# Loads, gathers and statistics put in another order in a graph-attention and expert-layer kernel

## The chip, the cores and the metric

The kernel runs on one core of a Trainium2 chip. The metric is the device time of one execution in microseconds (us). A profiled execution gives the trace: which instruction ran when on TensorE (PE; its weight loads are PEld), VectorE (DVE), ScalarE (ACT), GpSimd (POOL), and which DMAs SyncE (SP) and the others issued.

## What is computed

A graph-attention layer over 6,250 nodes with 256 features (8 heads of 32) and 100,000 edges sorted by destination, followed by a top-1 expert layer (8 experts, hidden size 1,024). Each with a layer norm ahead of it and a residual.

```python
xn = layernorm(x)
h = (xn @ W).reshape(N, H, C)
alpha = leaky_relu(a_src[src] + a_dst[dst], 0.2)
ex = exp(alpha - segment_max(alpha, dst)[dst])
attn = ex / (segment_sum(ex, dst)[dst] + 1e-16)
out = segment_sum(h[src] * attn[:, :, None], dst).reshape(N, 256) + bias + xn
x1 = x + layernorm(elu(out)) * ln_scale + ln_bias
# expert layer: softmax gate, first-come places in 8 buffers of fixed capacity
y_tok = ybuf[idx, pos] * (prob * kept)    # ybuf = relu(buf @ w1 + b1) @ w2 + b2
return x1 + y_tok
```

## The kernel before, in words

The program is written out by hand: each engine has its own instruction list, and semaphores alone order them. It has four blocks. At the end of a block every engine waits for every other one before the next block begins.

**Block one** (lines 170 to 523) normalises the 49 tiles of 128 nodes and projects them. SyncE loads `x` in five chunks (4, 10, 12, 12 and 11 tiles, list `starts`) right after the weights, then stores each projected tile `hrow` (132 KB) to the DRAM `table`, one store per tile (L261). `hrow` is a ring of four tiles: ScalarE's `copy_h(t)` (L326, L327) waits until the store of tile t-4 has landed. VectorE normalises the tiles of chunk i and takes, in between, the statistics of chunk i+1 (`stats`, `join`), so before the first tile of chunk i it waits for the load of chunk i+1 (`s_x[i + 1]`). ScalarE takes the square root for chunk i+1 (`deviation`) at a fixed tile. TensorE turns each tile (two transposes) and projects it (four matmuls). Once, at tile `SUMT`, it sums the edge counts that VectorE's `edge_counts` prepared at t == 3. After its last tile VectorE works out the schedule of the edge loop; GpSimd writes that to DRAM and reads it back in six DMAs (L296 to L301).

**Block two** (lines 526 to 1067) is the edge loop: 196 windows of 512 edges, handled in 82 batches of three steps. GpSimd gathers the table rows of each window with four indirect DMAs (784 in all, L663) into `G`, a ring of twelve windows. It may start window w from 4 on when `landed` has reached w-3, and from 12 on when `freed` has reached w-11. Both are given by SyncE, which goes through the windows in groups of three (list below): it first issues the edge loads due in the group (`load_edges`, three DMAs each, L624), then waits for each window's gathers, raises `landed`, and from the eleventh window on waits for the batch that used the oldest window and raises `freed`. ScalarE's `take_asrc` (L687) waits for `landed`. Before the loop ScalarE clears `acc` (L744) and VectorE adds the bias to `x`.

```python
for g in range(NG6):
    last = min(NBATCH, 4 * g + 2 if UN * (g + 1) + AHEAD <= RING else g + LEAD + 1)
    while loaded < last:
        load_edges(loaded)
        loaded += 1
```

**Block three** (lines 1086 to 1511) has two passes over 25 pairs of tiles. In the first, VectorE does `average`, `elu` and `stats` per pair (L1380, L1388, L1396), TensorE adds through PSUM, ScalarE takes the exponential (`exp_o`). All along GpSimd adds `ln_bias` to 49 tiles of reloaded `x` (L1225, two operands in SBUF). `HG` is 12: when the statistics of pair 12 are taken, VectorE joins those of the first twelve pairs (`join_stats(1)`, L1356 to L1360, also two operands in SBUF); five pairs later it finishes them (`join_scale(1)`). ScalarE's square root for them, `deviation(1)`, stands after the exponential of pair 16. In the second pass ScalarE normalises (`norm_v`), VectorE scales and adds the residual, TensorE transposes and makes the gate logits. Then the tokens get their places, and GpSimd fetches the first `EARLY` (two) of the four 128-row pieces of the first half-expert before the block ends.

**Block four** (lines 1514 to 1717) runs the expert layer in 16 half-experts of up to 512 rows. TensorE's matmuls fill it almost wholly. GpSimd gathers rows and scatters results; SyncE copies the rows of the residual to the output (L1568) once the late pieces of the first gather have landed.

Of the kernel before, what the change touches and what calls it, by code (L numbers as in the profile page):

```python
# [17 lines left out]
P = 128  # L18
# [9 lines left out]
SUB = 4  # L28
STEP = SUB * P
UN = 3  # L30
# [60 lines left out]
def build(nc, x, ed, srcw, dstp, W, att_s, att_d, bias, ln_s, ln_b, gate_w, gate_b, w1, b1, w2, b2, out):  # L91
# [40 lines left out]
    with ExitStack() as ctx:  # L132
# [31 lines left out]
        s_ei = [sem(f"s_ei{r}") for r in range(ES)]  # L164
        s_etab, s_tabs = sem("s_etab"), sem("s_tabs")
        s_const = sem("s_const")
        gate, gate_sp, gate_pe, gate_act, gate_dve = (sem(n) for n in ("gate", "gate_sp", "gate_pe", "gate_act", "gate_dve"))


        with ExitStack() as c1:  # L170
# [47 lines left out]

            starts = [0, 4, 14, 26, 38, NB]
            chunks = list(zip(starts[:-1], starts[1:]))  # L220
            XCH = len(chunks)
            SUMT = 9
            s_x = [sem1(f"s_x{i}") for i in range(XCH + 1)]
# [27 lines left out]
            @block.sync  # L251
            def _(sp):
                sp.dma_start(Ws, W.rearrange("(k p) d -> p k d", p=P)).then_inc(s_w, 16)
                for i, (t0, t1) in enumerate(chunks):
                    t1 = min(t1, NB - 1)
                    sp.dma_start(x_sb[:, t0:t1, :], x[t0 * P:t1 * P, :].rearrange("(t p) d -> p t d", p=P)).then_inc(s_x[i], 16)
                sp.wait_ge(s_tail0, 1)
                sp.dma_start(x_sb[0:TAIL, NB - 1, :], x[(NB - 1) * P:N, :]).then_inc(s_x[XCH], 16)
                for t in range(NB):
                    sp.wait_ge(s_hr, t + 1)  # L260
                    sp.dma_start(table[t * P:(t + 1) * P, :], hrow[:, t % 4, :]).then_inc(s_tab[t % 4], 16)  # L261
                for i in range(4):
                    sp.wait_ge(s_tab[i], 16 * len(range(i, NB, 4)))

            @block.gpsimd
            def _(pool):
# [25 lines left out]
                def by_batch(k):  # L292
# [8 lines left out]
                pool.dma_start(ntab.rearrange("a (b c) -> a b c", c=RW)[:, :, 0:UN],  # L301
                               listed(4)[:, 0:NG6 * UN].rearrange("a (b u) -> a b u", u=UN)).then_inc(s_tabs, 16)
            @block.scalar
            def _(act):
# [25 lines left out]
                for t in range(NB + 1):  # L330
                    for i in range(XCH - 1):
                        if t == max(chunks[i][0] + 2, chunks[i][1] - 3):
                            deviation(i + 1)
                    if t < NB:
                        copy_xt(t)
                    if t > 0:
                        copy_h(t - 1)
# [37 lines left out]
            def _(dve):  # L375
# [131 lines left out]
                for i, (a, b) in enumerate(chunks):  # L507
# [4 lines left out]
                    for t in range(a, b):  # L512
                        normalise(t)
                        for _ in range(each):
                            if nxt:
                                stats(nxt.pop(0))
                                if not nxt:
                                    join(i + 1)
                        if t == 3:
                            edge_counts()  # L520
# [5 lines left out]
        with ExitStack() as c2:  # L526
# [44 lines left out]

            GS = 4
            s_g = [sem2(f"s_g{r}") for r in range(GS)]
            landed, freed = sem2("landed"), sem2("freed")
# [18 lines left out]

            Gf2 = G[:, :, :].rearrange("p a b -> p (a b)")
            W = x_sb[:, AW:NB, :].rearrange("p t d -> p (t d)")[:, 0:NJ * ROW]
# [18 lines left out]
            def _(sp):  # L614
# [17 lines left out]
                for g in range(NG6):  # L632
                    last = min(NBATCH, 4 * g + 2 if UN * (g + 1) + AHEAD <= RING else g + LEAD + 1)
                    while loaded < last:
# [17 lines left out]
            @block.gpsimd  # L652
            def _(pool):
                for w in range(NWIN):
                    if w >= RING:
                        pool.wait_ge(freed, w - RING + 1)
                        own(pool, gate)
                    elif w >= GS:
                        pool.wait_ge(landed, w - GS + 1)
                        own(pool, gate)  # L660
                    for j in range(SUB):
                        o = (w % RING * SUB + j) * ROW
                        pool.indirect_dma_start(Gf2[:, o:o + ROW], None, table,  # L663
                                                bass.IndirectOffsetOnAxis(srcs[:, w * SUB + j:w * SUB + j + 1], 0)).then_inc(s_g[w % GS], 16)

# [406 lines left out]
        FETCH = 3  # L1072
        EARLY = MT // 2
        oe = KD * F + FC * D
# [11 lines left out]
        with ExitStack() as c3:  # L1086
# [146 lines left out]
            def _(act):  # L1233
# [29 lines left out]
                for g in range(NG):  # L1263
                    exp_o(g)
                    if g == HG + 4:
                        deviation(1)
                AHEAD = 3
# [76 lines left out]
            def _(dve):  # L1344
# [54 lines left out]
                for g in range(NG + 3):  # L1399
# [4 lines left out]
                    if 0 <= g - 3 < NG:  # L1404
                        stats(g - 3)
                    if g - 3 == HG:
                        dve.wait_ge(r_st, HG)
                        join_stats(1, 0, 2 * HG)
                    if g - 3 == HG + 5:
                        join_scale(1, 0, 2 * HG)  # L1410
# [103 lines left out]
        with ExitStack() as c4:  # L1514
# [41 lines left out]
            def _(sp):  # L1556
# [9 lines left out]

                sp.wait_ge(s_xe[0], 16 * (MT - EARLY))
                sp.dma_start(out, rows_d[0:N, 0:D]).then_inc(s_oc, 16)  # L1568
# [179 lines left out]
```

## Time and profile before

| | us |
|---|---|
| median of the runs (1783.4 to 1788.81) | 1784.17 |
| profiled execution | 1786.84 |
| its span in the trace | 1785.1 |
| around the span | 1.74 |
| block one, 0 to the first gather | 89.2 |
| first gather to last gather | 1007.3 |
| rest of block two, to 1139 | 42.6 |
| block three, to 1312 | 173 |
| block four | 473 |

The times of the stages are read from the timeline: starts of the first instructions of a block. VectorE is busy 72% of the span, TensorE 80%, GpSimd 52%, ScalarE 54%; these are averages over stages that have different limits. A timeline row gives the start, the length, the engine, the line, the tiles, the count where several are merged, and in brackets how long the engine was idle before and what ended that.

### The profile page before, as it was taken

The page shows a single profiled execution, that of the slowest core. Times are in us where ns is not written, and L with a number is a line of the kernel's source. Part 1 is how long each engine was busy: PE and PEld are TensorE (multiplying, and loading weights), DVE is VectorE, ACT ScalarE, POOL GpSimd, SP SyncE. Part 2 cuts the span into 40 slices and gives each one's busy share as a digit, 9 for nine tenths or more (in the row PEclk, how much of TensorE's full clock was granted, in tenths as well). Part 3 has the DMA queues.
Part 4 walks back from the last instruction along what each step waited for, and adds up shares of the span by engine and source line. Part 5 has one row for each costly group of instructions (what it writes and reads, how often), then busy time and mean ns, then how long its engine had stood idle before and what let it go on. Part 6 is the DMA issues. An engine that isn't in the chain of part 4 may idle for free. (4 is left out here: it accounts for less than half of the span.)

```text
span 1785.1 us, 43193 instructions
## 1 busy us (share of the span) xinstructions
PE 1425.7 (80%) x11513; PEld 1070.8 (60%) x11513; DVE 1276.9 (72%) x4193; ACT 968.9 (54%) x2680; POOL 933.3 (52%) x994
## 2 busy tenths in 40 slices
PE   5815878778777777887778877868559999999997
PEld 4614666666666666666666665528537666676665
DVE  6445898888888887998888987798725354453534
ACT  3565777777777767777767766326321322213121
POOL 0175777777777777777777774160023332323211
PEclk9957999989899998999898988985579999999999
DMA  6353444444444444444444442422245222203300
GB/s 214 109 148 86 110 109 108 108 108 108 107 110 108 108 108 110 108 109 109 108 108 108 109 109 67 145 91 93 55 134 164 73 71 82 82 30 87 79 0 7
DMA packets 134238, 177.86 MB, mean 100 GB/s; under 512 B 59637, under 2 KB 103392, under 8 KB 133980
## 3 DMA queue, kind: packets, MB, share of 16 engines
q0 software_dynamic: 44352, 120.54, 25.9%
q1 hardware_dynamic: 89180, 55.68, 10.7%
q14 instruction: 108, 0.88, 0.2%
q10 hardware_dynamic: 576, 0.39, 0.1%
q8 instruction: 22, 0.36, 0.1%
HBM read 156.46 MB, written 29.27 MB: 104 GB/s over the span
## 5 line engine op out<-in xcount | busy, mean ns | idle before, releaser
L663 POOL DMA_INDIRECT G<-table,srcs x784 | 757.3, 966 | 254.0 <-issue 196.7
L814 PE MATMUL bank<-x_sb,oh 128*128 128x264 f32 x1968 | 552.9, 430 | 17.6 <-DVE x_sb L1030 15.6
L814 PEld LDWEIGHTS bank<-x_sb,oh 128*128 128x128 f32 x1968 | 392.4, 210 | 106.5 <-issue 34.6
L1030 DVE TENSOR_TENSOR x_sb<-G,bank 128x1024 f32<-128x1024 f32 x246 | 291.9, 1214 | 7.2 <-ACT bank L693 3.7
L1658 ACT ACTIVATE G<-bank,b1s 128x465 f32<-128x465 f32 (+1 forms) x128 | 85.2, 667 | 327.3 <-PE bank L1619 321.5
L725 ACT ACTIVATE dist<-iota_n,drel 128x128 bf16<-128x128 f32 x820 | 248.9, 397 | 0.0
L1587 POOL DMA_INDIRECT out<-ohT,tabs x64 | 67.3, 1051 | 289.9 <-DVE ohT L1715 278.9
L772 PE MATMUL bank<-ident,scm 128*96 128x128 f32 x82 | 26.1, 319 | 151.7 <-ACT scm L687 125.7
L1053 DVE TENSOR_TENSOR acc<-acc,bank 128x264 f32 x246 | 104.9, 426 | 52.1 <-PE bank L814 32.7
L1677 DVE COPY oh<-bank 128x512 f32<-128x512 f32 x32 | 20.7, 686 | 163.7 <-PE bank L1609 163.7
L709 ACT COPY ohT<-bank 128x768 bf16<-128x768 bf16 x164 | 122.8, 802 | 0.9 <-PE bank L783 0.9
L740 ACT CAST oh<-ohT 128x1536 f32<-128x1536 bf16 x82 | 119.4, 1456 | 0.0
L1630 PE MATMUL bank<-acc,G 128*128 128x256 f32 (+1 forms) x512 | 112.6, 381 | 1.6 <-ACT G L1658 0.8
L1630 PE MATMUL bank<-w2f,G 128*128 128x256 f32 (+1 forms) x512 | 112.6, 381 | 0.6
L1619 PE MATMUL bank<-oh,w1f 128*128 128x512 f32 (+1 forms) x256 | 108.5, 583 | 0.8 <-DVE oh L1677 0.8
L772 PEld LDWEIGHTS bank<-ident,scm 128*96 128x96 f32 x82 | 11.0, 134 | 159.8 <-issue 159.0
L687 ACT COPY scm<-G 128x32 f32 x246 | 44.2, 243 | 114.6 <-SPq L54 114.0
L1619 PE MATMUL bank<-oh,acc 128*128 128x512 f32 (+1 forms) x256 | 106.2, 572 | 0.0
L1630 PEld LDWEIGHTS bank<-acc,G 128*128 128x128 f32 (+1 forms) x512 | 94.1, 185 | 19.1 <-issue 2.2
L734 ACT ACTIVATE ohT<-dist 128x1280 bf16<-128x1280 bf16 x82 | 104.2, 1270 | 2.6
L1630 PEld LDWEIGHTS bank<-w2f,G 128*128 128x128 f32 (+1 forms) x512 | 94.1, 185 | 17.5 <-issue 2.0
L763 PEld LDWEIGHTS bank<-dmb,ohT 128*128 128x128 bf16 x2952 | 82.2, 96 | 29.9 <-DVE dmb L954 14.4
(265 smaller groups left out, 2456.7 us busy)
## 6 DMA issues: line engine op xcount, KB each, us to landing
G<-table,srcs POOLq DMA_INDIRECT x784
acc<-in_L_ffn_w SPq DMA_DIRECT2D x8, 1024.0 KB, 7.5
table<-hrow SPq DMA_DIRECT2D x49, 132.0 KB, 1.7
out<-rows_d SPq DMA_DIRECT2D x1, 6250.0 KB
rows_d<-acc SPq DMA_DIRECT2D x6, 1024.0 KB, 4.6
G<-in_x SPq DMA_DIRECT2D x3, 1664.0 KB, 16.9
w1f<-in_L_ffn_w SPq DMA_DIRECT2D x4, 1024.0 KB, 5.2
w2f<-in_L_ffn_w SPq DMA_DIRECT2D x4, 1024.0 KB, 7.9
```

The lines of the kernel that those rows point to most:

```text
L663: pool.indirect_dma_start(Gf2[:, o:o + ROW], None, table, bass.IndirectOffsetOnAxis(srcs[:, w * SUB + j:w * SUB + j + 1], 0)).then_inc(s_g ...
L709: act.copy(ohTb[:, r % 2, half * NH:(half + 1) * NH, :].rearrange("p j e -> p (j e)"), bOHb[half]).then_inc(a_oh, 1)
L725: o = act.activation(dist[:, i, :], iota_n[:, :], ACT.Abs, scale=-1.0, bias=drel[:, r % 2, NJ - NA + i:NJ - NA + i + 1])
L734: act.activation(ohb[:, r % 2, NJ - NA:NJ, :], dist[:, :, :], ACT.Relu, scale=-1.0, bias=1.0).then_inc(a_one, 1)
L740: act.copy(oh[:, r % 2], ohb[:, r % 2]).then_inc(a_f32, 1)
L763: mm = pe.matmul(bDE[:, j * 16:j * 16 + 16], ohTb[:, r % 2, j, :], dmb[:, r % 2, i, j // SUB, :], start=(i == 0), stop=(i == 2))
L814: mm = pe.matmul(bAG[(r + u) % 2][:, 0:ROW], oh[:, r % 2, j, :], W[:, j * ROW:(j + 1) * ROW], start=(s == 0), stop=(s == SUB - 1))
L1030: dve.tensor_tensor(W4[:, u * SUB:(u + 1) * SUB].rearrange("p s h g -> p (s h) g")[:, :, 0:HC], g, e.unsqueeze(2).to_broadcast([P, SUB * H ...
L1053: dve.tensor_tensor(a, a, bAG[(r + u) % 2][:, 0:ROW], ALU.add).then_inc(d_acc, 1)
L1619: mm = pe.matmul(bank[2 + c % 4][:, 0:used[r % 2]], w1s[r // 2][:, k, c * P:(c + 1) * P], xT[r % 2][:, k, 0:used[r % 2]], start=(k == 0), ...
L1630: mm = pe.matmul(bank[6 + m % 2][0:pm, 0:D], h1[r % 2][:, c, m * P:m * P + pm], w2s[r // 2][:, c, :], start=(c == 0), stop=(c == FC - 1))
L1658: act.activation(h1[r % 2][:, c, 0:used[r % 2]], bank[2 + c % 4][:, 0:used[r % 2]], ACT.Relu, bias=b1s[:, bass.ds(e * FC + c, 1)]).then_in ...
```

## The change

Five edits. The `x` loads get six chunks, of which the first goes out alone, two more after the weights have landed, and three after the table stores of tiles 2, 10 and 18; ScalarE's square roots stand at the tiles `DEV`, and the edge counts and their sum come later. GpSimd gathers the first three windows (12 gathers) in block one, after all table stores have landed. SyncE's edge loads are spread as 4, 5, 5 and 3 over its first groups, where they were 0, 4, 4 and 9. `EARLY` becomes 4: the whole first gather of the expert layer lies in block three. The joins of the first half's statistics move: `join_stats(1)` seven pairs later, `join_scale(1)` to the last pair, `deviation(1)` behind the last exponential.

```diff
+        GS = 4
+        s_g = [sem(f"s_g{r}") for r in range(GS)]
+        PRE = UN
+        def gather_tile(pool, w, j):
+            o = (w % RING * SUB + j) * ROW
+            pool.indirect_dma_start(Gf2[:, o:o + ROW], None, table,
+                                    bass.IndirectOffsetOnAxis(srcs[:, w * SUB + j:w * SUB + j + 1], 0)).then_inc(s_g[w % GS], 16)
...
-            starts = [0, 4, 14, 26, 38, NB]
+            starts = [0, 4, 10, 20, 30, 40, NB]
+            DEV = [2, 8, 16, 23, 31]
-            SUMT = 9
+            SUMT = 14
...
-                for i, (t0, t1) in enumerate(chunks):
-                    t1 = min(t1, NB - 1)
+                def load_x(i):
+                    t0, t1 = chunks[i][0], min(chunks[i][1], NB - 1)
                     sp.dma_start(x_sb[:, t0:t1, :], x[t0 * P:t1 * P, :].rearrange("(t p) d -> p t d", p=P)).then_inc(s_x[i], 16)
-                sp.wait_ge(s_tail0, 1)
-                sp.dma_start(x_sb[0:TAIL, NB - 1, :], x[(NB - 1) * P:N, :]).then_inc(s_x[XCH], 16)
+                load_x(0)
+                sp.wait_ge(s_w, 48)
+                load_x(1)
+                load_x(2)
                 for t in range(NB):
                     sp.wait_ge(s_hr, t + 1)
                     sp.dma_start(table[t * P:(t + 1) * P, :], hrow[:, t % 4, :]).then_inc(s_tab[t % 4], 16)
+                    if t in (2, 10, 18):
+                        load_x(3 + t // 8)
+                    if t == 18:
+                        sp.wait_ge(s_tail0, 1)
+                        sp.dma_start(x_sb[0:TAIL, NB - 1, :], x[(NB - 1) * P:N, :]).then_inc(s_x[XCH], 16)
...
+                for i in range(4):
+                    pool.wait_ge(s_tab[i], 16 * len(range(i, NB, 4)))
+                for w in range(PRE):
+                    for j in range(SUB):
+                        gather_tile(pool, w, j)
...
-                        if t == max(chunks[i][0] + 2, chunks[i][1] - 3):
+                        if t == DEV[i]:
                             deviation(i + 1)
...
-                        if t == 3:
+                        if t == 12:
                             edge_counts()
...
-                    last = min(NBATCH, 4 * g + 2 if UN * (g + 1) + AHEAD <= RING else g + LEAD + 1)
+                    last = min(NBATCH, 5 * g + 6 if UN * (g + 1) + AHEAD <= RING else g + LEAD + 1)
...
-                for w in range(NWIN):
+                for w in range(PRE, NWIN):
...
-        EARLY = MT // 2
+        EARLY = MT
...
                 for g in range(NG):
                     exp_o(g)
-                    if g == HG + 4:
-                        deviation(1)
+                deviation(1)
...
-                    if g - 3 == HG:
+                    if g - 3 == HG + 7:
                         dve.wait_ge(r_st, HG)
                         join_stats(1, 0, 2 * HG)
-                    if g - 3 == HG + 5:
+                    if g - 3 == NG - 1:
                         join_scale(1, 0, 2 * HG)
...
-                sp.wait_ge(s_xe[0], 16 * (MT - EARLY))
+                sp.wait_ge(s_xe00, 16 * EARLY)
                 sp.dma_start(out, rows_d[0:N, 0:D]).then_inc(s_oc, 16)
```

## Rows read from the trace of the kernel before

**Rows 1.** Windows: busy PE, PEld, DVE, ACT, POOL; granted clock, DMA share, GB/s

```profile
37.00:81.00 44.00, 43.64 (x229) 35.39 (x227) 27.89 (x115) 28.35 (x119) 1.46 (x2) 1.00 0.35 118
...
162.00:1095.00 933.00, 739.99 (x8495) 591.26 (x8494) 803.88 (x2940) 688.80 (x2074) 709.20 (x735) 0.92 0.42 108
...
1174.00:1188.00 14.00, 0.75 (x2) 0.00 (x0) 13.96 (x4) 0.69 (x1) 13.63 (x21) 0.71 0.00 0
...
1220.00:1260.00 40.00, 40.00 (x197) 40.00 (x197) 32.81 (x68) 25.30 (x49) 0.00 (x0) 0.50 0.37 127
```

**Rows 2.** Timeline, GpSimd's gathers (start, us, engine, line, idle before)

```profile
89.17 1.15 POOL L663 DMA_INDIRECT G<-table,srcs  x1 [4.03 <-POOLq L170]
...
161.88 0.96 POOL L663 DMA_INDIRECT G<-table,srcs  x1 [11.51 <-SPq L54]
```

**Rows 3.** Timeline, block one, several engines, in order of time

```profile
13.61 0.41 DVE L396 TENSOR_SCALAR x_sb<-x_sb,mv,rstd 128x256 f32<-128x256 f32 x1 [0.31 <-DMA x_sb<-in_x]
...
29.14 0.38 ACT L326 COPY hrow<-bank 128x264 f32<-128x264 f32 x1 [4.06 <-DMA table<-hrow]
...
80.95 0.17 ACT L327 COPY adst<-bank 128x8 f32<-128x8 f32 x1
...
84.58 0.56 POOL L301 DMA_DIRECT2D tabs<-sched_i  x1
...
88.86 11.54 ACT L744 ACTIVATE acc<-ones 128x1848 f32<-128x1848 f32 x7 [7.73 <-PEq L170]
```

**Rows 4.** DMA view of 14 to 26 us (KB each, us to landing)

```profile
DMA packets 4138, 4.18 MB, mean 349 GB/s; under 512 B 65, under 2 KB 4137, under 8 KB 4137
...
table<-hrow SPq DMA_DIRECT2D x4, 132.0 KB, 6.3
```

**Rows 5.** Page, part 6, whole run (KB each, us to landing)

```profile
table<-hrow SPq DMA_DIRECT2D x49, 132.0 KB, 1.7
```

**Rows 6.** Timeline, start of block two: SyncE's edge loads, ScalarE's first copy

```profile
89.80 4.38 SPq L624 DMA_DIRECT2D ei<-in_ed  x6
...
107.01 0.54 ACT L687 COPY scm<-G 128x32 f32 x3 [6.61 <-SPq L54]
...
107.94 1.38 SPq L624 DMA_DIRECT2D ei<-in_ed  x3
...
110.39 1.37 SPq L624 DMA_DIRECT2D ei<-in_ed  x3
```

**Rows 7.** Timeline, block three, several engines in order of time

```profile
1154.14 33.49 POOL L1225 TENSOR_TENSOR G<-G,ohT 128x256 f32<-128x256 f32 x49 [12.88 <-DMA G<-in_x]
...
1171.38 0.74 DVE L1396 BATCH_NORM_STATS2 st<-acc 128x6 f32<-128x256 f32 x2
...
1173.23 0.74 DVE L1396 BATCH_NORM_STATS2 st<-acc 128x6 f32<-128x256 f32 x2
...
1173.89 13.79 DVE L1356 TENSOR_TENSOR mean<-st 128x24 f32<-128x24 f32 x1
...
1187.61 0.18 DVE L1357 TENSOR_TENSOR var<-st 128x24 f32<-128x24 f32 x1
...
1193.52 1.28 ACT L1246 ACT_TABLE_LOAD   x1
...
1206.26 0.40 DVE L1380 TENSOR_TENSOR oh<-acc,bank 128x256 f32<-128x256 f32 x1
...
1213.29 1.12 PE L1312 MATMUL bank<-ident,acc 128*128 128x128 f32 x4 [4.97 <-DVE acc L1424]
```

**Rows 8.** Timeline, end of block three and start of block four

```profile
1309.25 1.02 POOL L1229 DMA_INDIRECT acc<-rows_d,tabs  x1 [0.30 <-issue]
...
1312.82 1.09 ACT L1644 ACTIVATE acc<-acc 128x256 f32<-128x256 f32 x2 [13.00 <-PEq L1086]
...
1318.90 1.09 ACT L1644 ACTIVATE acc<-acc 128x256 f32<-128x256 f32 x2 [4.99 <-DMA acc<-rows_d,tabs]
...
1321.95 16.26 PE L1619 MATMUL bank<-oh,w1f 128*128 128x512 f32 x32 [0.78 <-DVE oh L1677]
```

More of the change, by code:

```diff
@@ L165, in build @@
         s_etab, s_tabs = sem("s_etab"), sem("s_tabs")
+        GS = 4
+        s_g = [sem(f"s_g{r}") for r in range(GS)]
+        Gf2 = G[:, :, :].rearrange("p a b -> p (a b)")
+        PRE = UN
+        assert PRE < GS
+        def gather_tile(pool, w, j):
+            o = (w % RING * SUB + j) * ROW
+            pool.indirect_dma_start(Gf2[:, o:o + ROW], None, table,
+                                    bass.IndirectOffsetOnAxis(srcs[:, w * SUB + j:w * SUB + j + 1], 0)).then_inc(s_g[w % GS], 16)
         s_const = sem("s_const")
@@ L570, in build @@
             a4 = sb2("a4", [P, NJ, HEADS])
-            GS = 4
-            s_g = [sem2(f"s_g{r}") for r in range(GS)]
             landed, freed = sem2("landed"), sem2("freed")
@@ L592, in build @@
             bOHb = [bOH[i][:, 0:NJ // 2 * P // 2].bitcast(BF16) for i in range(2)]
-            Gf2 = G[:, :, :].rearrange("p a b -> p (a b)")
             W = x_sb[:, AW:NB, :].rearrange("p t d -> p (t d)")[:, 0:NJ * ROW]
@@ L661, in _ @@
                     for j in range(SUB):
-                        o = (w % RING * SUB + j) * ROW
-                        pool.indirect_dma_start(Gf2[:, o:o + ROW], None, table,
-                                                bass.IndirectOffsetOnAxis(srcs[:, w * SUB + j:w * SUB + j + 1], 0)).then_inc(s_g[w % GS], 16)
+                        gather_tile(pool, w, j)
             @block.scalar
```

## The prediction

> **What bounds the kernel now.** The chain that ended last covers only the expert layer, so it says nothing on four of the five edits. I read the windows by stage first, then the timeline at each place that the diff touches.
>
> In the edge loop, from 162 to 1095 us, GpSimd starts 735 gathers in 933 us, one every 1.27 us, each 0.96 us long with 0.30 us ahead of it (933 less 709.2, over 735) [rows 1, 2]. No stage waits longer than that: the loop runs at GpSimd's issue pace, and VectorE (804 of 933 us) has room. So what counts ahead of it is when the 49th gather starts. It does at 161.88, after 11.51 us of waiting on SyncE [rows 2]: the ring of twelve windows was full and `freed` was late, since SyncE was still issuing nine batches of edge loads at 2.45 us each (110.39 less 107.94) [rows 6].
>
> In block three the window 1174 to 1188 shows TensorE busy 0.75 us, though VectorE counts 13.96 us in four instructions [rows 1]. One of them, the first add of `join_stats(1)` on 128x24, lasts 13.79 us from 1173.89 [rows 7]; the next add of that size, at 1187.61, lasts 0.18. It ends at 1187.68; GpSimd's 49 adds end at 1154.14 + 33.49 = 1187.63 [rows 7]. An add with two SBUF operands on VectorE got through only when GpSimd's run was over. The per-pair work, which has one operand in PSUM, ran beside it at 1.85 us a pair (1173.23 less 1171.38) [rows 7].
>
> **Statistics joined later: -14.5.** VectorE goes on with pair 16 at 1173.9. The start of the last pair's average, 1206.26 now [rows 7], comes 8 x 1.85 us later. Seven of these lie before the moved join: it starts at 1186.8, waits 0.8 us for GpSimd's last add, and takes 0.75 us. So 1173.9 + 14.8 + 1.6 = 1190.2, 16.1 earlier; that also holds about 3 us of slow pairs after the stall, when TensorE was slow again and ScalarE switched tables twice. A part is given back. From the last average to the first transpose of the second pass it is 7.0 us now (1213.29) [rows 7]. After: 4.3 to the last statistics (covering the square root with its table load of 1.28 [rows 7]), 0.5 for `join_scale(1)`, two `norm_v` of 1.05, 0.65 each for scale and residual: 8.2. The second half's `join_scale(2)` now waits in line and costs 0.3 on the next pair. From then on the pairs pass at TensorE's pace, 2.45 us at a granted clock of 0.50, the 1.2 GHz level [rows 1], as now. 16.1 - 1.2 - 0.3 = 14.5 or so; with the wait between 0 and 2 us, 13 to 16.
>
> The Trainium skill (SBUF — State Buffer, section "SBUF: two separate sides") says that the shared port pair is locked by whichever instruction starts first, for that whole instruction, a two-SBUF-input VectorE operation against a GpSimd one that reads SBUF. By that sentence VectorE would have waited one GpSimd add, 0.68 us; the trace shows it waiting to the end of all that were left, 13.6 us. By the rule alone this edit would gain under 1 us.
>
> **The `x` loads: -3.6.** From 37 to 81 us TensorE passes a tile every 1.15 us (229 instructions, six a tile, in 44 us) [rows 1]. Block one starts its tiles at 13.61, when the second chunk has landed, and ends them at 81.12 [rows 3]: 67.5 us for 49 tiles, which take 56.4 at that pace. Of the 11.1 us lost, 4.06 are one wait of `copy_h` on a table store [rows 3], while the DMAs run at 349 GB/s and stores take 6.3 us to land instead of 1.7 [rows 4, 5]. That wait goes: -4.1, and -1.5 for the slow tiles after it (estimate). The second chunk is 768 KB instead of 1280 but is issued only after the weights; I take -1.0 (0 to -2.5). In return three loads of up to 1280 KB now stand ahead of a store on SyncE's queue: 0.5 us to issue, 3.75 us at 349 GB/s. The next store lands some 6 us later, and its ring slot is needed after four tiles, 4.6 us. Less what is issued ahead I count a stall of 1.0 us for each: +3.0. Bounds: nothing, if stores land in 1.7 us anyhow, and 4.06 each as in the wait now; so this part lies between -6.6 and +5.6, nearer to the first, since each load meets an empty queue. The edge counts (1.9 us on VectorE, now at tile 12) and the wait of tile 10 for the first late chunk are hidden in VectorE's lead over TensorE, 0.33 us per pure normalisation against 1.15; uncovered they cost 1 to 2 us. VectorE's last square root comes four tiles sooner with nine tiles behind it instead of eleven, so the schedule's DMAs, now ending at 85.1 [rows 3], end before the last store has landed.
>
> The Trainium skill (DMA: Bandwidth & Descriptors, "Queues, rings and completion order") says that one queue's descriptors are consumed in ring order on each DMA engine; this speaks against loads between stores. By it the three stalls are real; by the median landing of 1.7 us they would be nothing and the part -6.6.
>
> **Gathers in block one and the spread loads: -3.3.** The last store lands at about 81.1 + 0.4 + 1.7 = 83.2 now, 79.6 after. GpSimd then issues 12 gathers, 15.2 us, to 95.1. But the block's end waits for GpSimd, and everything is queued behind that: SyncE's first edge load comes 4.66 us after GpSimd's last instruction now (89.80 against 85.14 [rows 3, 6]), so at 99.8 instead of 89.80. ScalarE's clearing of `acc` (11.54) and VectorE's bias move with it, off the path. SyncE issues two batches (4.38 [rows 6]), then the four new ones of group 0 (9.8) and the aside store (0.4), and only then raises `landed`: 114.6. ScalarE's first copy is at 114.7 instead of 107.01 [rows 6], 7.7 later. GpSimd has gathered window 3 by 104.3 and waits for `landed` until 114.6: a new wait of 10 us. From there eight windows of four gathers, 40.6 us, bring the 49th gather to 155.2. It needs `freed`: groups 1 to 3 (5, 5 and 3 loads, 31.9 us) end at about 149, window 10 lands at 152, the first weighing is done by 142. So no wait there, with about 2 us to spare. 161.9 - 155.2 = 6.7, of which 3.6 are the previous part. From then on GpSimd issues without a stop, and the loop's end moves as a whole. Bounds: 5 us less if `freed` is late again, 3 more if SyncE issues faster.
>
> **Whole first gather in block three: -2.3.** Two gathers of 1.3 us move ahead of the barrier, which comes 2.6 us later: ScalarE at 1315.4 for 1312.82 [rows 8]. But then its four normalisations run through (2.06 us), where it now waits 4.99 for the late two [rows 8]; turn 1.1, copy 0.7, start 1319.6 for 1321.95 [rows 8]. If the fourth gather lands late it is 1.5, never more than 3. The copy to the output starts 2.5 us earlier too, with the same lead.
>
> **Sum.** 6.7 + 14.5 + 2.3 = 23.5. The profiled execution took 1786.84, 1.74 around a span of 1785.1: about 1763.3 after. The median of the runs is 2.67 lower, 1784.17: 1760.7.
>
> **Rivals.**
> - *The ramp gives nothing.* The stores behind the loads stall by 3 us each, or `freed` is late once more. For it: one such wait stands in the trace. Against: queues are empty when the loads start. 16.8 us gained, 1767.4.
> - *The stall belongs to the join, not to GpSimd.* Then 13.8 us come at pair 19. For it: the add alone is named. Against: it ends within 0.05 us of GpSimd's run. Also the case in which the Trainium skill's lock sentence above holds as written. 6.7 + 2.3 - 1.5 = 7.5 gained, 1776.7.
> - *TensorE keeps its 2.4 GHz level in the second pass.* Then VectorE sets the pace, 2.0 us a pair instead of 2.45 (32.81 of 40 us [rows 1]): 11 us more, 1749.5. Against: there is still a gap of some 6 us ahead of that pass.
> - *Slower: the gathers lose their pace.* Beside VectorE's preparations the first gather takes 1.15 us [rows 2], 1.45 with its 0.30, instead of 1.27. Were the loop so shifted against VectorE that one gather in four (184) lost 0.19 us, 35 us would be lost and the time 1795.6. It decides from some 155 gathers on (23.5 + 5.4 over 0.19), one in five. Against: in 933 us the gathers pass VectorE in every position and average 1.27.
> - *A gather does not start early.* Already in the sum: the first does, ScalarE's first copy does not.
>
> **How the numbers follow.** Forecast as summed 0.70; ramp nothing 0.16; stall stays 0.05; high clock 0.05; slower 0.02; rest 0.02, within measurement. About 0.3% (5.4 us) can be told from no change. The forecast's own range is 1755 to 1766; the ramp rival widens it upward: 1753 to 1769. Faster 0.95, same 0.03, slower 0.02.
>
> **What would show it.** Block three: the first add of `join_stats(1)` under 2 us and ending with GpSimd's run; TensorE without a gap before it. Edge loop: the 49th gather near 155; a GpSimd wait of about 10 us near 104 to 115; 0.30 us before each later gather. ScalarE's first edge copy near 115. Block one: last `copy_h` near 77.5, table waits of about 1 us after tiles 2, 10 and 18. Block four: first L1619 matmul 2.3 us sooner after the schedule. The forecast fails if that add stays long or if gathers wait again after the 49th.

## The result, and the profile after

The changed kernel takes 1773.79 us (median; 1768.33 to 1779.09) where the kernel before took 1784.13 beside it: a ratio of 0.9936, interval 0.9918 to 0.9953. It is faster by 10.3 us, not by 23.5. The profiled execution has a span of 1776.0 us for 1785.1. In two of the runs below, the later join alone and the four batches ahead, one execution took over 1900 us at a granted clock of 0.714; the times given for these two are medians of the others.

The stages tell where the rest went. Start of an instruction in us, read from the timelines; "second" is a second profiled execution of the changed kernel (below).

| | before | after | second |
|---|---|---|---|
| last `copy_h`, its first copy | 80.68 | 89.58 | 83.40 |
| first gather | 89.17 | 92.04 | 85.86 |
| first edge load of SyncE | 89.80 | 111.34 | 105.21 |
| 49th gather | 161.88 | 167.97 | 161.91 |
| last gather | 1095.48 | 1101.79 | 1096.27 |
| `aside` read back, block three's first DMA | 1138.98 | 1145.75 | 1140.34 |
| first transpose of the second pass | 1213.29 | 1206.84 | 1199.54 |
| first L1619 matmul (L1639 after) | 1321.95 | 1313.14 | 1305.86 |
| span | 1785.1 | 1776.0 | 1769.6 |

The 49th gather was to come 6.7 us sooner and comes 6.1 later. Behind it the loop keeps its pace. From `aside` to the second pass it is 61.1 us for 74.3, and from there to the first expert matmul 106.3 for 108.7.

Block one of the changed kernel on ScalarE (timeline: start, us, line; in brackets the idle time before and what ended it); L352 is `copy_h`, L326 in [rows 3]:

```profile
29.36 0.38 ACT L352 COPY hrow<-bank 128x264 f32<-128x264 f32 x1 [2.82 <-DMA table<-hrow]
...
43.02 0.38 ACT L352 COPY hrow<-bank 128x264 f32<-128x264 f32 x1 [2.84 <-DMA table<-hrow]
...
57.55 0.38 ACT L352 COPY hrow<-bank 128x264 f32<-128x264 f32 x1 [4.44 <-DMA table<-hrow]
...
85.53 0.38 ACT L352 COPY hrow<-bank 128x264 f32<-128x264 f32 x1 [1.75 <-DMA table<-hrow]
...
89.58 0.38 ACT L352 COPY hrow<-bank 128x264 f32<-128x264 f32 x1 [0.47 <-PE bank L386]
```

SyncE at the first of the late loads, and later:

```profile
21.91 0.44 SPq L268 DMA_DIRECT2D x_sb<-in_x  x1
22.69 12.28 SPq L276 DMA_DIRECT2D table<-hrow  x8
...
111.34 14.25 SPq L647 DMA_DIRECT2D ei<-in_ed  x18
```

The one wait of 4.06 us in [rows 3] is gone, and three came instead, each at the fifth tile after a load (7, 15 and 23). The later 1.75 us (85.53) falls beside GpSimd's schedule DMAs. The store of tile 3 is issued 0.8 us behind a load of 1280 KB; the DMA view of 21 to 30 us shows how long the load and the stores took to land, and the last line, from the view of 22.6 to 23.2 us, the store right behind the load:

```profile
x_sb<-in_x SPq DMA_DIRECT2D x1, 1280.0 KB, 6.9
table<-hrow SPq DMA_DIRECT2D x6, 132.0 KB, 4.7
...
table<-hrow SPq DMA_DIRECT2D x1, 132.0 KB, 6.6
```

Behind the second and the third load that store took 7.2 and 7.7 us. The `hrow` ring gives a store four tiles of 1.14 us, 4.6 us, before `copy_h` needs its place again.

VectorE waits for the late loads as well, before it normalises tiles 10, 20 and 30 (2.40, 2.42 and 2.64 us; the first and the third):

```profile
28.92 0.41 DVE L422 TENSOR_SCALAR x_sb<-x_sb,mv,rstd 128x256 f32<-128x256 f32 x1 [2.40 <-DMA x_sb<-in_x]
...
54.78 0.41 DVE L422 TENSOR_SCALAR x_sb<-x_sb,mv,rstd 128x256 f32<-128x256 f32 x1 [2.64 <-DMA x_sb<-in_x]
```

The first two of these waits end 0.4 us before `copy_h` goes on, the third 2.8 us. So it is not shown that an end of the store waits alone would have given all of their time back.

The windows of the changed kernel, columns as in [rows 1]:

```profile
37.00:81.00 44.00, 38.45 (x176) 30.14 (x175) 25.79 (x109) 21.38 (x89) 1.45 (x2) 0.88 0.44 145
57.00:65.00 8.00, 6.68 (x19) 5.08 (x20) 4.81 (x19) 3.10 (x13) 0.00 (x0) 0.57 0.21 73
162.00:1095.00 933.00, 741.02 (x8530) 592.49 (x8527) 803.98 (x2936) 687.32 (x2072) 708.67 (x735) 0.93 0.42 109
...
1210.00:1255.00 45.00, 45.00 (x222) 45.00 (x222) 37.73 (x79) 29.18 (x57) 0.00 (x0) 0.50 0.34 117
```

From 37 to 81 us TensorE runs 176 matmuls, not 229. Behind the third wait, from 57 to 65, its granted clock is 0.57, most of it the 1.2 GHz level. The edge loop and the second pass look as in [rows 1].

GpSimd's gathers, to be held against [rows 2] (the first, the twelfth, the 17th, the 49th):

```profile
92.04 1.04 POOL L174 DMA_INDIRECT G<-table,srcs  x1 [5.55 <-DMA table<-hrow]
...
106.03 0.95 POOL L174 DMA_INDIRECT G<-table,srcs  x1 [0.30 <-issue]
...
126.91 0.96 POOL L174 DMA_INDIRECT G<-table,srcs  x1 [11.04 <-SPq L54]
...
167.97 0.95 POOL L174 DMA_INDIRECT G<-table,srcs  x1 [0.30 <-issue]
```

The first gather waits for the last store. The 17th waits 11.04 us for SyncE, as foreseen (10). From the first gather to the 49th it is 75.9 us, where the prediction had 75.6.

Block three, for [rows 7] (GpSimd's adds, the moved join, the second pass):

```profile
1161.50 33.56 POOL L1246 TENSOR_TENSOR G<-G,ohT 128x256 f32<-128x256 f32 x49 [13.47 <-DMA G<-in_x]
...
1192.32 2.81 DVE L1376 TENSOR_TENSOR mean<-st 128x24 f32<-128x24 f32 x1
1195.05 0.19 DVE L1377 TENSOR_TENSOR var<-st 128x24 f32<-128x24 f32 x1
...
1206.84 1.12 PE L1332 MATMUL bank<-ident,acc 128*128 128x128 f32 x4 [5.54 <-DVE acc L1444]
```

The add starts at 1192.32 and ends when GpSimd's 49 adds end, at 1195.06: 2.81 us, not 13.79. The start of block four, for [rows 8]:

```profile
1309.12 2.08 ACT L1664 ACTIVATE acc<-acc 128x256 f32<-128x256 f32 x4 [15.73 <-PEq L1107]
...
1313.14 16.00 PE L1639 MATMUL bank<-oh,w1f 128*128 128x512 f32 x32 [0.78 <-DVE oh L1697]
```

ScalarE's four normalisations run in one piece of 2.08 us; the wait of 4.99 is gone.

### The profile page after: what moved, and what is told of

Its sections match the earlier page's. It is cut to its first block and busy times, and to the rows that moved or that the text cites. A ratio compares the mean times of both kernels' runs of the same rounds, so it can differ in the third digit from the quotient of the medians.

```text
span 1776.0 us, 43202 instructions
## 1 busy us (share of the span) xinstructions
PE 1433.3 (81%) x11513; PEld 1076.4 (61%) x11513; DVE 1265.1 (71%) x4200; ACT 967.0 (54%) x2679; POOL 932.6 (53%) x994
## 5 line engine op out<-in xcount | busy, mean ns | idle before, releaser
L1639 PE MATMUL bank<-oh,w1f 128*128 128x512 f32 (+1 forms) x256 | 108.3, 582 | 0.8 <-DVE oh L1697 0.8
L1639 PE MATMUL bank<-oh,acc 128*128 128x512 f32 (+1 forms) x256 | 106.2, 573 | 0.0
```

The lines of the kernel that those rows point to most:

```text
L1639: mm = pe.matmul(bank[2 + c % 4][:, 0:used[r % 2]], w1s[r // 2][:, k, c * P:(c + 1) * P], xT[r % 2][:, k, 0:used[r % 2]], start=(k == 0), ...
```

## The experiments

**The x loads put back.**

```diff
 # the changed kernel, its x loads (square roots' tiles, edge counts) as in the kernel before
-                    if t in (2, 10, 18):
-                        load_x(3 + t // 8)
...
-            starts = [0, 4, 10, 20, 30, 40, NB]
+            starts = [0, 4, 14, 26, 38, NB]
...
```

> The changed kernel with its x loads, their chunks, the square roots' tiles and the place of the edge counts put back as before; the other four edits stay. Theory A (the x loads between the table stores cost block one 8.6 us instead of saving 3.6): no wait of copy_h on a table store after tile 7, last copy_h near 81 instead of 89.6, 49th gather near 159.4 instead of 168.0, and the time about 8.6 us below the changed kernel's 1773.8, near 1765. Rival B (the gathers ahead of the block's end cost it, the loads little): the time stays within 3 us of 1773.8.

Measured: 1769.91, ratio 0.9907 (0.9892 to 0.9922). The changed kernel without this edit is faster than with it. One wait on a store is left (3.56 us, tile 4), the last `copy_h` starts at 79.53, the 49th gather at 161.27. That is 1.9 us later than theory A put it: the first gather now comes straight behind GpSimd's schedule DMAs (83.88, 0.3 us after the last of them), and one gather on the way waits 2.06.

**The x loads alone.**

```diff
 # the kernel before, with these lines, the new chunks, square roots' tiles and edge counts only
+                    if t in (2, 10, 18):
+                        load_x(3 + t // 8)
...
```

> The kernel before with the x loads between table stores alone (chunks, square roots' tiles and edge counts as in the changed kernel). Theory A: copy_h waits of 2.8 to 4.4 us a few tiles after each load, last copy_h near 89.6 instead of 81.0, the 49th gather and all behind it 8.6 us later: 1792.7. Rival B: within 3 us of 1784.1.

Measured: 1785.63, ratio 1.0001 (0.9991 to 1.0011). By the time rival B, by the trace half of A: block one ends as late as expected, but little of it arrives at the 49th gather.

```profile
57.41 0.38 ACT L335 COPY hrow<-bank 128x264 f32<-128x264 f32 x1 [4.59 <-DMA table<-hrow]
...
88.22 0.38 ACT L335 COPY hrow<-bank 128x264 f32<-128x264 f32 x1 [0.47 <-PE bank L369]
```

```profile
163.82 0.95 POOL L672 DMA_INDIRECT G<-table,srcs  x1 [11.06 <-SPq L54]
```

The last `copy_h` is 7.5 us later, SyncE's first edge load (92.14 for 89.80) 2.3 and the 49th gather 1.9. In the kernel before, block one ends with GpSimd's schedule DMAs (84.58 the last [rows 3]), not with the stores. So the stores had some 5 us of cover, and the loads used that up. In the changed kernel the gathers wait for the last store itself, and the cover is gone.

**The same loads on another queue.**

```diff
 # the changed kernel; in ScalarE's loop, after copy_h(t - 1), instead of SyncE's
+                    if t - 1 in (2, 10, 18):
+                        i = 3 + (t - 1) // 8
...
+                        act.dma_start(x_sb[:, t0:t1, :], x[t0 * P:t1 * P, :].rearrange("(t p) d -> p t d", p=P)).then_inc(s_x[i], 16)
...
```

> The changed kernel with the three late x loads (and the tail's) issued by ScalarE, on its own queue, after copy_h of the same tiles 2, 10 and 18, and not by SyncE between the stores. Theory A1 (the stores wait because they stand behind the load in one queue): no wait of copy_h over 0.5 us, last copy_h near 79 (ScalarE gives 4 x 0.5 us to the issues), 1763. Rival A2 (the load takes the 16 DMA engines, whatever queue it is in): the waits of 2.8 to 4.4 us stay, and the time stays near 1773.8.

Measured: 1766.52, ratio 0.9897 (0.9882 to 0.9913), against 0.9936 for the changed kernel. The three named waits, and the last `copy_h`:

```profile
27.09 0.38 ACT L347 COPY hrow<-bank 128x264 f32<-128x264 f32 x1 [0.96 <-DMA table<-hrow]
...
39.11 0.38 ACT L347 COPY hrow<-bank 128x264 f32<-128x264 f32 x1 [0.53 <-DMA table<-hrow]
...
46.87 0.38 ACT L347 COPY hrow<-bank 128x264 f32<-128x264 f32 x1 [0.70 <-DMA table<-hrow]
...
77.43 0.38 ACT L347 COPY hrow<-bank 128x264 f32<-128x264 f32 x1 [0.57 <-DMA table<-hrow]
```

Waits of 2.8 to 4.4 us become 0.5 to 1.0. They are not all: `copy_h(6)` at 25.23 and `copy_h(23)` at 48.89 are late as well, each when a store lands. Counted over the 1.14 us of a tile, the store waits cost 3.4 us, for 9.2 in the changed kernel. From 21 to 30 us as many bytes pass (2.21 MB for 2.09), and the median store lands in 2.6 us. But here the first load starts at 19.51, ahead of that stretch; the store of tile 3 by itself (DMA view of 21.0 to 21.5 us) shows what the load does to it:

```profile
table<-hrow SPq DMA_DIRECT2D x1, 132.0 KB, 5.9
```

So the move to another queue ended most of the waiting, but a store beside a load is slow as well. The slowest store beside each of the three loads took 5.9, 5.6 and 5.6 us to land; right behind a load in one queue it was 6.6, 7.2 and 7.7, undisturbed 1.7. Most of the delay is thus there on either queue, as A2 has it, and the place in the queue (A1) adds 0.7 to 2.1 us. These count in full, because the `hrow` ring covers only the first 4.6 us. The Trainium skill (DMA: Bandwidth & Descriptors, "Queues, rings and completion order") has each DMA engine take its queues in turn, packet by packet, and each ring in its order; 5.9 us beside the load and 6.6 behind it agree with that. The 49th gather starts at 155.69; the prediction had said 155.2 for the change, and 77.5 for the last `copy_h`.

**The loads in small pieces on SyncE's queue.**

```diff
 # the changed kernel; PIECE gives one load of two tiles after each of 15 stores
+                    if t in PIECE:
+                        i, t0 = PIECE[t]
...
```

> The changed kernel with the three late x loads cut into pieces of two tiles (256 KB), one piece after a store, from tile 2 on, all on SyncE's queue. Theory A1: a store stands behind 256 KB, 0.75 us at 349 GB/s, and lands in some 2.5 us; the ring of four rows gives it 4.6 us, so copy_h never waits, last copy_h near 78 and 1762. Rival A2 (what counts is the bytes that pass beside the stores, not how long one load is): waits add up to the same 9 to 12 us and the time stays near 1773.8.

Measured: 1777.41, ratio 0.9956 (0.9942 to 0.9969), slower than the changed kernel (0.9936, and 0.9927 in the run below). `copy_h` waits for stores only once (0.66 us), as A1 has it, and yet the last one starts at 89.11. The stores behind the pieces take 4.1 us to land (median of 21 to 30 us), not the 2.5 of A1, but that is within the ring's 4.6. A new wait took the place of the old one: VectorE's, for the last piece of a chunk.

```profile
30.91 0.41 DVE L427 TENSOR_SCALAR x_sb<-x_sb,mv,rstd 128x256 f32<-128x256 f32 x1 [4.73 <-DMA x_sb<-in_x]
...
48.04 0.41 DVE L427 TENSOR_SCALAR x_sb<-x_sb,mv,rstd 128x256 f32<-128x256 f32 x1 [5.37 <-DMA x_sb<-in_x]
...
60.93 0.41 DVE L427 TENSOR_SCALAR x_sb<-x_sb,mv,rstd 128x256 f32<-128x256 f32 x1 [5.31 <-DMA x_sb<-in_x]
```

The pieces were issued too late, so this run doesn't tell A1 from A2, neither by its time nor by its rows.

**The later join alone.**

```diff
 # the kernel before, with these lines and deviation(1) behind the last exponential
-                    if g - 3 == HG:
+                    if g - 3 == HG + 7:
...
-                    if g - 3 == HG + 5:
+                    if g - 3 == NG - 1:
```

> The kernel before with the later join of the first half's statistics (and ScalarE's square root moved behind its loop) alone. Theory J (the 13.8 us add waited for GpSimd's adds): the first add of join_stats(1) takes 1 to 3 us and ends with GpSimd's 49 adds, the first transpose of the second pass comes 13 to 14.5 us earlier, about 1200, and the time is 1771 to 1772. Rival K (the stall goes with the join wherever it stands): the add takes about 13.8 us again and the time stays near 1784.

Measured: 1769.1 for 1782.33, ratio 0.9921 (0.9908 to 0.9934). One edit alone brings as much as the whole change. The add takes 1.21 us and ends with GpSimd's run, and from `aside` (1137.06) to the second pass it is 59.4 us for 74.3:

```profile
1184.65 1.21 DVE L1355 TENSOR_TENSOR mean<-st 128x24 f32<-128x24 f32 x1
...
1196.48 1.12 PE L1311 MATMUL bank<-ident,acc 128*128 128x128 f32 x4 [6.12 <-DVE acc L1423]
```

**A gap in GpSimd's run.**

```diff
 # the kernel before
                 for t in range(NB):
+                    if t == 36:
+                        pool.wait_ge(q_xl, 36)
```

> The kernel before with one wait of GpSimd on its own 36th add in the middle of its 49 (a short gap at about 1178.8); the join stands where it stood. Theory G1 (VectorE's add gets through in the first gap between GpSimd's adds): the first add of join_stats(1) ends at the gap, about 4.9 us long instead of 13.8, and the time is some 8 us lower, 1776. Theory G2 (it waits for the last of GpSimd's adds, whatever lies between): 13.8 us as now, 1784. Theory G3 (one GpSimd add holds it for its own length only): already excluded by the 13.8, which would be 0.7.

Measured: 1776.76 for 1782.33, ratio 0.9962 (0.9947 to 0.9976): 5.6 us, not the 8 of G1. Four of the five operations of `join_stats(1)` around the gap, each with two operands in SBUF:

```profile
1172.27 4.96 DVE L1358 TENSOR_TENSOR mean<-st 128x24 f32<-128x24 f32 x1
1177.16 0.18 DVE L1359 TENSOR_TENSOR var<-st 128x24 f32<-128x24 f32 x1
...
1177.49 0.60 DVE L1361 SCALAR_TENSOR_TENSOR dif<-dif 128x24 f32<-128x24 f32 x1
1178.12 0.65 DVE L1362 SCALAR_TENSOR_TENSOR var<-var,dif 128x24 f32<-128x24 f32 x1
```

GpSimd's run starts at 1152.51, and its 36th add ends at about 1152.51 + 36 x 0.684 = 1177.1 (0.684 is 33.5 over 49). There VectorE gets through (G1), with 13 adds still to come.

The last two lines limit this. GpSimd's adds ran on again, from 1177.25, 1178.01 and 1178.69, and these two operations, 0.18 us long behind the run (1187.94 and 1188.16 in the kernel before), ended with the first and the second of them. So a run of adds does not shut VectorE out altogether: the first add waited for all that came before the pause, these two for one each. What makes the difference stays open; they are another operation, and they come behind the pause. The Trainium skill (SBUF — State Buffer, "SBUF: two separate sides"), on which the prediction drew, has the lock held for one instruction. The 0.60 and 0.65 us agree with that; the 4.96 and 13.79 us don't, and for the first add the measurement decides.

**No early gathers.** First with the loads on ScalarE's queue:

```diff
 # the run with the loads on ScalarE's queue
-        PRE = UN
+        PRE = 0
```

> The changed kernel with the late x loads on ScalarE's queue (as in the run on that) and no gather before the end of the first part; the edge loads stay spread. Theory P (the twelve early gathers, 15.2 us, hold up the first part's end and with it SyncE's edge loads, for which GpSimd then waits 10.8 us): first edge load near 84 instead of 99.2, no long wait of GpSimd before the 49th gather, which starts near 145.5 instead of 155.7, and the time is 10 us below that run's 1766.5, near 1756.5. Rival Q (the ring is full again and the 49th gather waits for the freed windows): 155 or later and 1766 or more.

Measured: 1749.14 for 1782.33, ratio 0.9812 (0.9799 to 0.9825). The first gather and the 49th, and SyncE's first edge loads:

```profile
82.97 1.15 POOL L174 DMA_INDIRECT G<-table,srcs  x1 [6.39 <-POOLq L180]
...
144.41 0.98 POOL L174 DMA_INDIRECT G<-table,srcs  x1 [0.30 <-issue]
```

```profile
83.60 14.20 SPq L649 DMA_DIRECT2D ei<-in_ed  x18
```

The first gather comes 3.1 us later than with early gathers (79.89) and the 49th 11.3 sooner, since SyncE's edge loads start at 83.60 for 99.17 and GpSimd never waits for them. By the ratios it is 15 us; the run with early gathers was profiled in its fastest execution (1761.85 of a median of 1766.52). Then in the changed kernel itself, loads still on SyncE's queue:

```diff
 # the changed kernel
-        PRE = UN
+        PRE = 0
```

> The changed kernel without the twelve gathers in the first part and with nothing else altered: the late x loads stay on SyncE's queue, the edge loads stay spread. Theory P (the early gathers hold up SyncE's edge loads by 15.2 us, and GpSimd then waits 11.0 us for these): first edge load 4 to 5 us after the last copy_h, no wait of GpSimd over 1 us up to the 49th gather, which starts some 62 us after the first one: 155.5 instead of 168.0, and the time 12 us lower, near 1761. Rival Q (with the loads on SyncE's queue the freed windows come late and the 49th gather waits): 165 or later and 1771 or more.

Measured: 1760.72, ratio 0.9861 (0.9841 to 0.9881); the changed kernel beside it took 1772.22. So the early gathers cost it 11.5 us. The 49th gather starts 61.7 us after the first (86.61 and 148.27), as theory P had it.

**The spread alone.**

```diff
 # the kernel before
-                    last = min(NBATCH, 4 * g + 2 if UN * (g + 1) + AHEAD <= RING else g + LEAD + 1)
+                    last = min(NBATCH, 5 * g + 6 if UN * (g + 1) + AHEAD <= RING else g + LEAD + 1)
```

> The kernel before with SyncE's edge loads spread over its groups (5g+6 batches instead of 4g+2) alone. Theory P (the spread removes the wait of the 49th gather, and the early gathers of the change give it back by holding up the loads): first gather near 89.2 as before, no wait of GpSimd over 1 us up to the 49th gather, which starts 61.5 us after the first, near 150.7 instead of 161.9, and the time is 11 us lower, near 1773. Rival Q (the wait is not SyncE's but the first weighing's): the 49th gather still near 160 and the time near 1784.

Measured: 1772.72 for 1783.96, ratio 0.9935 (0.9921 to 0.9948): 11.2 us from two numbers in one line. The wait of 11.51 us [rows 2] is gone, and from the first to the 49th gather it is 61.5 us for 72.7. The first gather starts 2.1 us sooner than in [rows 2], though nothing ahead of it was changed: so much do two executions differ in block one.

```profile
87.04 1.15 POOL L663 DMA_INDIRECT G<-table,srcs  x1 [3.79 <-POOLq L170]
...
148.52 0.96 POOL L663 DMA_INDIRECT G<-table,srcs  x1 [0.30 <-issue]
```

**Four batches ahead instead of six.**

```diff
 # the run with the loads on ScalarE's queue, early gathers kept
-                    last = min(NBATCH, 5 * g + 6 if UN * (g + 1) + AHEAD <= RING else g + LEAD + 1)
+                    last = min(NBATCH, 5 * g + 4 if UN * (g + 1) + AHEAD <= RING else g + LEAD + 1)
```

> The changed kernel with the late x loads on ScalarE's queue, and SyncE's groups cut at 5g+4 batches instead of 5g+6: four batches ahead of the first report of landed windows instead of six. Theory S (GpSimd's 10.8 us at the 17th gather are SyncE's six batches at 2.4 us): that wait becomes about 6 us, the last group has five loads (12.3 us) that fit its three windows, the 49th gather starts near 151 instead of 155.7, and the time is 4.9 us below 1766.5, near 1761.6. Rival T (the loads moved to later groups make the 49th gather wait for freed windows): no gain, 1766.

Measured: 1759.8, ratio 0.9869 (0.9852 to 0.9886). The wait at the 17th gather falls from 10.79 to 5.91 us, as S has it; 2.07 us come back at the 49th, which starts at 153.97 (for 155.69). By the ratios that is 5 us (0.9897 less 0.9869), of which the traces show 1.7 at the 49th gather; the loads on ScalarE's queue were timed beside other runs of before, so the size is uncertain.

**The changed kernel again.**

```diff
 # no edit: the changed kernel
```

> The changed kernel once more, for a second profiled execution beside the one with a span of 1776.0 us, since its times lie between 1768 and 1779. Theory V1 (what differs is how long copy_h waits for table stores): an execution near 1768 has its last copy_h near 82 to 85 instead of 89.6, and everything behind it earlier by as much. Theory V2 (what differs lies behind block one): last copy_h within 1 us of 89.6 whatever the span.

Measured: 1772.22 for 1786.61, ratio 0.9927 (0.9912 to 0.9942). Its profiled execution (column "second" above) took 6.4 us less than the first, and nearly all of that lies in block one: the last `copy_h` is 6.2 us sooner, the 49th gather 6.1. The waits on stores are nearly the same (3.13, 2.56 and 4.49 us). What differs most is how fast TensorE goes on behind them: 4.7 of the 5.6 us between the first and the last `copy_h` are slower tiles there, and 1.1 a wait on a store near the end (1.75 us in the first execution, 0.66 here). The same windows here:

```profile
37.00:81.00 44.00, 38.67 (x194) 31.17 (x193) 24.83 (x106) 23.67 (x99) 4.67 (x8) 0.96 0.44 143
57.00:65.00 8.00, 8.00 (x39) 6.44 (x38) 3.12 (x11) 4.59 (x19) 0.00 (x0) 0.88 0.29 101
```

So V1 is right on the place and wrong on the cause: it is less the length of the waits than the clock behind them, 0.88 here and 0.57 there from 57 to 65 us. Why the clock differs stays open.

**Smaller and earlier loads on ScalarE's queue.**

```diff
 # the fastest run (no early gathers, loads on ScalarE's queue)
-                    if t - 1 in (2, 10, 18):
+                    if t - 1 in (0, 2, 6, 8, 14, 16):
...
```

> The kernel of the run without early gathers and with the late x loads on ScalarE's queue (1749.1), with each of these loads cut into two of five tiles and issued earlier, after copy_h of tiles 0, 2, 6, 8, 14 and 16. There 48 tiles took 60.3 us from the first to the last copy_h, 5.6 us more than 48 times 1.14. Theory A1 (loads on another queue disturb the stores only by their length at one time, and VectorE waited for a load that came late): 2 us lost instead of 5.6, last copy_h near 75.5, 1745.5. Rival A2 (the bytes take the same share of the DMA engines however cut, and loads that start earlier meet the first stores): 5 us or more still lost, 1749.

Measured: 1750.52 for 1786.61, ratio 0.9804 (0.9791 to 0.9818), not to be told from 0.9812. Five named waits on stores between 0.84 and 1.70 us remain in the first half, the last `copy_h` starts at 75.89 and the 49th gather 2.7 us sooner, at 141.69; but the loop behind it is 2.5 us longer (last gather at 1075.94 for 1076.19). From the 49th gather to the last the runs take between 931.8 and 934.7 us, and the run without early gathers is the shortest of them, so these 2.5 us need not come from the edit. 4.4 us are lost over the tiles (59.1 less 54.7) instead of 5.6: nearer to A2, though 1.3 of them stand at tiles 12 and 14, where the edge counts and their sum come.

## Why the prediction was wrong

**The failed step is the x loads: "a stall of 1.0 us for each: +3.0", taken between 0 and 4.06.** That stores stall behind the loads was foreseen, the size was not. Counted over the 1.14 us of a tile, the three waits cost 2.6, 2.6 and 4.0 us in the first execution and 2.9, 2.3 and 4.1 in the second: 9.2 and 9.3 us instead of 3.0 (the tile behind each wait gives 0.5 back). I took the load at 3.75 us of transfer and the next store to land some 6 us after the load was issued; it landed 7.4, 8.0 and 8.8 us after it, the third behind the tail's load as well. Ring order, as the sentence from the Trainium skill had it, is the smaller part of this: beside a load on the other queue a store still takes 5.9 us. "Nearer to the first, since each load meets an empty queue" was the wrong choice between the ends: the long wait that stood in the trace, 4.06, was the near row. I left out what follows a wait: tiles of 1.4 to 2.4 us while TensorE's clock is low, which cost 7.1 us in the first execution and 2.4 in the second, though I had counted 1.5 us of them for the wait that goes. And two things that I took to be hidden in VectorE's lead were not: the wait of tile 10 for the first late chunk (VectorE 2.40 us, and TensorE 1.52 for VectorE, to 29.39, beside the store wait), and the edge counts, for which TensorE waits 1.14 us (to 32.49) in the run with the loads on ScalarE's queue. What I did expect of this edit came: the wait of 4.06 went, and the first `copy_h` starts at 17.35 for 18.56. In sum block one ends 8.9 us later in one execution and 2.7 in the other; I had -3.6, and +5.6 as the worst.

**Gathers and spread loads: -3.3 was nearly a cancellation.** The working held (75.9 us from first to 49th gather for 75.6, the wait of 11.04 for 10), but I booked two edits as one number. The spread alone brings 11.2 us, the early gathers cost 11.5. The prediction itself counted that "everything is queued behind" the later end of block one, and didn't ask what the time would be without the gathers. With all but the x loads (the first run) the 49th gather is 0.6 us sooner; of the 2.7 that miss, 0.7 lie in the schedule's DMAs that the first gather waits for and 1.8 in one wait at the 29th.

**Statistics joined later: -14.5.** Measured 13.2, 15.1 and, alone, 14.9 us from `aside` to the second pass. The first add took 2.81, 2.02 and 1.21 us, where I had a wait of 0.8: the join meets the end of a run whose start depends on the reload of `x`. **Whole first gather: -2.3.** Measured 2.4.

**The rivals.** "The ramp gives nothing", given 0.16, named the mechanism that came, stalls of 3 us behind the loads; the second execution is that case to the step (49th gather 161.91 for 161.88), and the first is worse than it. I should have let it reach past zero. The stall did not belong to the join: alone it is gone, and the gap ends it. TensorE kept the 1.2 GHz level in the second pass (0.50). The gathers kept their pace.

**The better kernel.** The change without early gathers and with the late loads on ScalarE's queue takes 1749.14, 0.9812 of before. By the runs: later join 13.2 us alone, spread 11.2 alone, whole first gather 2.4 (from the trace). The rest, 33.2 less 26.8, falls to the x loads on ScalarE's queue if the parts add up; the traces show 4.1 of it (49th gather at 144.41, for 148.52 with the spread alone), and that edit was not run alone. With the loads on SyncE's queue and no early gathers the gain is 25.9 (1760.72 for 1786.61), about the sum of the other three: there the x loads bring nothing, as they do alone (1.0001).

## What to carry to other kernels

Price each edit alone, with its sign, before adding: the one number -3.3 stood for two parts that measured -11.2 and +11.5. Hold the landing of a store against the slack of its buffer ring: here 1.7 us undisturbed, 5.9 beside a load and 6.6 to 7.7 behind it, with 4.6 of slack. What is over the slack is a wait, and then comes the slow stretch behind the wait; so 0.7 to 2.1 us less of landing, on another queue, took more than half of the waiting away. When work is moved ahead of a barrier, count what starts behind that barrier, and what the moved work itself will wait for.

## What the runs showed of the hardware

VectorE's first add with two SBUF operands waited for a pause of GpSimd, not for the end of one GpSimd add: 13.79 us against a run without pause, 4.96 where GpSimd waited once on itself. Two later operations with two SBUF operands waited for one GpSimd add each (0.60 and 0.65 us, for 0.18 behind the run). A store of 132 KB landed in 1.7 us undisturbed, 5.9 beside a 1280 KB load on another queue and 6.6 and 7.2 behind one in its own. And the same program came out of nearly the same waits at two granted clocks, 0.57 and 0.88 from 57 to 65 us, and was 6 us apart by the 49th gather.
